# Moving the router rows of the first tiles into attention and reordering TensorE's work beside the top-half search

**Profiler page.** The page is one execution under the profiler, slowest core; times in us unless marked ns, Lnnn a source line. Parts: engine busy times, 40 slices in busy tenths (PEclk is TensorE's granted clock), DMA queues, the critical chain, the costliest instruction groups (busy, mean ns, idle before and its releaser), DMA issues. The chain is left out here.

```text
span 638.1 us, 13116 instructions; the slowest of 8 cores (635.3 to 638.1 us)
## 1 busy us (share of the span) xinstructions
PE 572.5 (90%) x5253; PEld 195.6 (31%) x5253; DVE 520.2 (82%) x629; ACT 452.4 (71%) x935; POOL 94.0 (15%) x172
## 2 busy tenths in 40 slices
PE   4999986687988999999999999999999998998986
PEld 1233422232333223323233233223333332222443
DVE  0355657999789999999999999999999999871456
ACT  1355253354577778878888889899988988998346
POOL 9003223212322010202001010011001002002000
PEclk9999987577899899999999999999999999999779
DMA  8900434310011000000000000000001100000001
GB/s 252 331 4 1 80 62 56 75 31 6 2 26 34 17 6 2 7 1 7 2 2 6 2 2 6 3 2 7 3 1 35 60 2 2 16 2 1 0 1 53
DMA packets 11517, 19.21 MB, mean 30 GB/s; under 512 B 2732, under 2 KB 9432, under 8 KB 11328
## 3 DMA queue, kind: packets, MB, share of 16 engines
q1 hardware_dynamic: 11024, 17.65, 10.8%
q10 hardware_dynamic: 432, 0.72, 0.5%
HBM read 14.67 MB, written 3.59 MB: 29 GB/s over the span
## 5 line engine op out<-in xcount | busy, mean ns | idle before, releaser
L1322 ACT ACTIVATE probs<-scores 128x512 f32<-128x512 f32 (+5 forms) x733 | 352.4, 546 | 90.9 <-PE scores L1371 82.0
L449 DVE TENSOR_REDUCE part_max<-max_scores 128x2 f32<-128x1024 f32 (+3 forms) x378 | 393.0, 1106 | 20.8 <-PE max_scores L376 12.8
L1401 PE MATMUL out_acc<-probs,v_keys 128*32 128x256 f32 (+4 forms) x2704 | 218.8, 396 | 3.7 <-ACT probs L1322 1.3
L376 PE MATMUL max_scores<-k_rows,q_rows 64*128 64x512 bf16 (+5 forms) x784 | 147.4, 377 | 26.8 <-DVE part_max L449 24.7
L1371 PE MATMUL scores<-q_rows,k_rows 64*128 64x512 bf16 (+5 forms) x733 | 148.6, 360 | 4.3 <-ACT probs L1322 3.3
L1401 PEld LDWEIGHTS out_acc<-probs,v_keys 128*32 128x32 f32 (+1 forms) x2704 | 53.8, 108 | 96.4 <-issue 59.1
L1371 PEld LDWEIGHTS scores<-q_rows,k_rows 64*128 64x128 bf16 (+1 forms) x733 | 48.7, 95 | 96.2 <-ACT probs L1322 81.4
L376 PEld LDWEIGHTS max_scores<-k_rows,q_rows 64*128 64x128 bf16 (+1 forms) x784 | 37.7, 95 | 117.6 <-DVE part_max L449 79.3
L1264 POOL TENSOR_SCALAR_AFFINE_SELECT probs<-probs 128x256 f32<-128x256 f32 (+1 forms) x104 | 41.7, 405 | 135.2 <-ACT probs L1322 134.7
L878 DVE TENSOR_TENSOR gated<-gate,image_then_tokens 128x448 f32<-128x448 f32 x36 | 24.0, 710 | 33.7 <-ACT gate L828 29.8
L828 ACT ACTIVATE gate<-max_scores,consts 128x448 f32<-128x448 f32 x36 | 21.1, 632 | 28.8 <-PE max_scores L746 22.6
(11 more groups left out here) (200 smaller groups left out, 368.3 us busy)
## 6 DMA issues: line engine op xcount, KB each, us to landing
image_then_tokens<-in_x SPq DMA_DIRECT2D x4, 754.0 KB, 14.5
image_then_tokens<-in_x SPq DMA_DIRECT2D x4, 580.0 KB, 13.1
q_rows<-q_parts_dram SPq DMA_DIRECT2D x36, 56.0 KB
consts<-in_constants SPq DMA_DIRECT2D x1, 1792.0 KB, 21.3
q_parts_dram<-q_st SPq DMA_DIRECT2D x7, 168.0 KB, 2.8
k_rows<-k_parts_dram SPq DMA_DIRECT2D x36, 28.0 KB
heads_dram<-image_then_tokens SPq DMA_DIRECT2D x40, 18.0 KB
rotated_then_sums<-heads_dram SPq DMA_DIRECT2D x6, 112.0 KB
```

Of the source, the lines that this page charges most:

```text
L376: last = nc.tensor.matmul(x.max_scores[to:to + m, n % M_RING, v, 0:keys], x.q_rows[half(v), g, p, q0:q0 + m], x.k_rows[half(v), g, k0:k0 + ...
L449: nc.vector.tensor_reduce(x.part_max[0:m, u % 2, i, :, p, c], x.max_scores[0:m, n % M_RING, :, 0:keys], AX_X, ALU.max).then_inc(x.max_used, 1)
L1322: nc.scalar.activation(probs[0:keys, k % P_RING, s, o:width[t]], banks[bank_of[n]][0:keys, o:width[t]], ACT.Exp, scale=float(HD) ** -0.5). ...
L1401: last = nc.tensor.matmul(out_acc[VW * s:VW * s + VW, lo:hi], v_keys[0:keys, g, j, v], probs[0:keys, k % P_RING, s, lo:hi], start=(j == 0 ...
```

**Starting point.**

| what | value |
|---|---|
| time, median of 3 runs | 639.97 us (639.83 to 640.48) |
| the profiled execution's own time | 639.92 us |
| span of its slowest core (core 4) | 638.1 us; the eight cores 635.3 to 638.1 us |
| PE busy | 572.5 us, 90% of the span |
| DVE busy | 520.2 us, 82% |
| ACT busy | 452.4 us, 71% |
| granted TensorE clock, mean, core 4 | 0.949 of full speed |

**Computes.**

```python
h = tok(x); h = concat([h, txt], 1)              # tokens of 64 channels
h = h + attention(layernorm(h))                  # 8 query heads, 4 key/value heads, causal
x = layernorm(h)                                 # the final stage begins inside this line
weights = x @ wr + br                            # router: one number a token
_, idx = top_k(weights, s // 2)                  # the top half, less one
sel = x[idx[: k - 1]]
y = (gelu(sel @ w1 + b1) @ w2 + b2) * w_sel      # tanh form of gelu
h = h + scatter(zeros, idx, y) + x
```

**Patch.**

1. The products of the router with the first three tiles (`route`) and the centring of the router's weights leave `finish`. They are issued in attention: `route` behind the first scores of the 9th, 6th and 2nd step from the end, the centred weights with the first projection, the transposes of the router rows behind attention's last outputs. VectorE makes both copies, which ScalarE made before.
2. In `finish`, VectorE writes these router numbers before it takes the inverse of the sums.
3. `LEAD_IN` now holds `first` of tile 0, `second` of tile 0, the first half of `first` of tile 1, and a `turn`. `spread`, the widening of the last tile's inverse deviations (`rstd_wide` on ScalarE, then eight products), moves from ahead of the first count to behind the second, and VectorE's `normalise` from the second round to the third. The low half of the key is made in the second round.
4. `BETWEEN` is dealt out anew. `first` of the last tile stands behind the last count; `turn` of tile 2 behind the ties.
5. ScalarE loads the table of gelu at the start, that of the root behind the square of the last tile, and gelu's again behind the root.

```diff
...
+ROUTES_BEFORE_END = (9, 6, 2)
 SIDES_BEFORE_END = (30, 28, 26, 24, 21, 19, 16, 14, 12)
...
         self.total_ready = sem("total_ready")
+        self.routes = sbuf("first_router_rows", [STRIPS - HALVES, CT])
+        self.centred_weights = sbuf("centred_router_weights", [P, HALVES])
+        self.weights_ready = sem("centred_weights_ready")
+        self.weights_copied = sem("centred_weights_copied")
+        self.routes_ready = sem("first_routes_ready")
+        self.routes_copied = sem("first_routes_copied")
+        self.router_ready = sem("first_routes_turned")
...
         side_ps = max_scores[:, 0, 0, 0:CT]
+        routes_ps = side_ps[0:STRIPS - HALVES]
+        router_ps = max_scores[0:ROWS, 1, 1, 0:STRIPS * RUN].rearrange("p (j s) -> p j s", s=STRIPS)
+        centred_weights_ps = max_scores[:, 1, 1, TILE - HALVES:TILE]
         banks = [scores[:, n] for n in range(S_RING)] + [max_scores[:, 0, 1], max_scores[:, 1, 0]]
...
+        route_at = {len(STEPS) - before: m for m, before in enumerate(ROUTES_BEFORE_END)}
         side_at = {len(STEPS) - before: (n % 3, n // 3) for n, before in enumerate(SIDES_BEFORE_END)}
...
                     nc.vector.tensor_tensor(v, centred[:, m], y, ALU.mult).then_inc(last.normed_ready, 1)
+                dve.wait_ge(last.weights_ready, 1)
+                nc.vector.tensor_copy(last.centred_weights[:], centred_weights_ps).then_inc(last.weights_copied, 1)
...
                 normalise_tile(2)
+                dve.wait_ge(last.routes_ready, CTILES - 1)
+                nc.vector.tensor_copy(last.routes[:], routes_ps).then_inc(last.routes_copied, 1)
...
                         pe.wait_ge(max_used, len(order))
+                        nc.tensor.matmul(centred_weights_ps, const("centre"), const("wr"), start=True, stop=True).then_inc(last.weights_ready, 1)
                     else:
...
                     nc.tensor.matmul(side_ps, const("mean"), square, start=True, stop=True).then_inc(var_ready, 1)
+                def route(m):
+                    if m == 0:
+                        pe.wait_ge(var_copied, CTILES - 1)
+                    pe.wait_ge(last.normed_ready, m + 1)
+                    a = CONST_AT["wr_by_strip"][0] + m * (STRIPS - HALVES)
+                    nc.tensor.matmul(routes_ps, consts[:, a:a + STRIPS - HALVES], deviation[:, m], start=(m == 0), stop=(m == CTILES - 2),
+                                     skip_group_check=True).then_inc(last.routes_ready, 1)
...
                     score_pair(k, 0)
+                    if k in route_at:
+                        route(route_at[k])
                     if k in side_at:
...
                 outputs(len(STEPS) - 1, 1)
-LEAD_IN = [("sums", 3, 0), ("centred_weights", 3, 0), ("early_heads", 3, 0), ("route", 0, 0), ("route", 1, 0), ("project", 3, 0), ("route", 2, 0),
-           ("centre", 3, 0), ("raw", 3, 0), ("variance", 3, 0), ("raw", 3, 1), ("turn_routes", 3, 0), ("first", 0, 0), ("turn", 0, 0),
-           ("first", 0, 1), ("spread", 3, 0)]
-BETWEEN = [[("second", 0, 0)], [("first", 1, 0), ("turn", 0, 1)], [("turn", 1, 0), ("first", 1, 1)], [("first", 2, 0), ("second", 1, 0)],
-           [("first", 2, 1), ("turn", 1, 1)], [("second", 2, 0)], [("turn", 2, 0), ("first", 3, 0)], [("turn", 2, 1), ("first", 3, 1)],
-           [("second", 3, 0), ("turn", 3, 0), ("turn", 3, 1)]]
+                pe.wait_ge(last.routes_copied, 1)
+                for j in range(RUN):
+                    last_turned = nc.tensor.transpose(router_ps[:, j, 0:STRIPS - HALVES], last.routes[:, j:CT:RUN],
+                                                      const("identity")[0:STRIPS - HALVES, 0:STRIPS - HALVES])
+                last_turned.then_inc(last.router_ready, 1)
+LEAD_IN = [("sums", 3, 0), ("first", 0, 0), ("early_heads", 3, 0), ("first", 0, 1), ("project", 3, 0), ("turn", 0, 0),
+           ("centre", 3, 0), ("raw", 3, 0), ("variance", 3, 0), ("raw", 3, 1), ("second", 0, 0), ("first", 1, 0)]
+BETWEEN = [[("turn", 0, 1)], [("spread", 3, 0), ("turn", 1, 0)], [("first", 1, 1)], [("second", 1, 0)],
+           [("first", 2, 0), ("turn", 1, 1)], [("first", 2, 1), ("turn", 2, 0)], [("second", 2, 0)], [("first", 3, 0), ("first", 3, 1)],
+           [("turn", 2, 1), ("second", 3, 0), ("turn", 3, 0), ("turn", 3, 1)]]
 WORK = LEAD_IN + [item for items in BETWEEN for item in items]
...
         sums_inverse = sbuf("last_sums_inverse", [P, CT])
-        centred_weights = sbuf("centred_router_weights", [P, HALVES])
-        routes = sbuf("first_router_rows", [STRIPS - HALVES, CT])
         deviations = sbuf("last_deviations", [ROWS, RUN, HALVES])
...
         var_ps = proj_bank[0:ROWS, 0:RUN * HALVES].rearrange("p (j e) -> p j e", e=HALVES)
-        centred_weights_ps = count_bank[:, TILE - HALVES:TILE]
-        routes_ps = sums_bank[0:STRIPS - HALVES, 0:CT]
         spread_ps = spread_bank[:, 0:CT]
...
         sums_inverted = sem("last_sums_inverted")
-        weights_ready = sem("centred_weights_ready")
-        weights_copied = sem("centred_weights_copied")
-        routes_ready = sem("first_routes_ready")
-        routes_copied = sem("first_routes_copied")
-        router_ready = sem("first_routes_turned")
         heads_ready = sem("last_heads_ready")
...
-                def centre_weights(m, _):
-                    nc.tensor.matmul(centred_weights_ps, const("centre"), const("wr"), start=True, stop=True).then_inc(weights_ready, 1)
                 def early_heads(m, _):
...
                     nc.tensor.matmul(proj_ps, const("wo"), attn[:, m], start=True, stop=False, skip_group_check=True)
-                def route(m, _):
-                    a = CONST_AT["wr_by_strip"][0] + m * (STRIPS - HALVES)
-                    nc.tensor.matmul(routes_ps, consts[:, a:a + STRIPS - HALVES], normed[:, m], start=(m == 0), stop=(m == END - 1),
-                                     skip_group_check=True).then_inc(routes_ready, 1)
-                def turn_routes(m, _):
-                    pe.wait_ge(routes_copied, 1)
-                    for j in range(RUN):
-                        last_product = nc.tensor.transpose(router_ps[:, j, 0:STRIPS - HALVES], routes[:, j:CT:RUN],
-                                                           const("identity")[0:STRIPS - HALVES, 0:STRIPS - HALVES])
-                    last_product.then_inc(router_ready, 1)
...
-                    pe.wait_ge(weights_copied, 1)
+                    pe.wait_ge(last.weights_copied, 1)
                     for j in range(RUN // 2 * part, RUN // 2 * (part + 1)):
-                        last_product = nc.tensor.matmul(router_ps[:, j, STRIPS - HALVES:], h2[:, m, j:CT:RUN], centred_weights[:],
+                        last_product = nc.tensor.matmul(router_ps[:, j, STRIPS - HALVES:], h2[:, m, j:CT:RUN], last.centred_weights[:],
                                                         start=True, stop=True)
...
-                do = {"sums": sums, "centred_weights": centre_weights, "early_heads": early_heads, "route": route,
-                      "turn_routes": turn_routes, "project": project, "centre": centre, "variance": variance,
+                do = {"sums": sums, "early_heads": early_heads,
+                      "project": project, "centre": centre, "variance": variance,
                       "raw": raw_weights, "spread": spread_rstd, "first": first, "second": second, "turn": turn_tile}
...
                 act.wait_ge(last.eps_set, 1)
-                nc.scalar.activation(warm[:], last.eps[:], ACT.Sqrt).then_inc(warmed, 1)
+                nc.scalar.activation(warm[:], last.eps[:], ACT.Gelu_apprx_tanh).then_inc(warmed, 1)
                 act.wait_ge(warmed, 1)
...
                         nc.scalar.activation(square, spread_ps, ACT.Square).then_inc(squared, 1)
-                    elif kind == "centred_weights":
-                        act.wait_ge(weights_ready, 1)
-                        nc.scalar.copy(centred_weights[:], centred_weights_ps).then_inc(weights_copied, 1)
-                    elif kind == "route" and m == END - 1:
-                        act.wait_ge(routes_ready, END)
-                        nc.scalar.copy(routes[:], routes_ps).then_inc(routes_copied, 1)
+                        nc.scalar.activation(warm[:], last.eps[:], ACT.Sqrt).then_inc(warmed, 1)
                     elif kind == "variance":
...
                         copy_turned(m, part)
+                copy_turned(END - 1, 1)
                 scale(END - 1, 0, ROWS)
...
                 link(nc.vector.memset(zeros[:], 0.0))
+                w_of = w[:].rearrange("p (s j) -> p s j", j=RUN)
+                dve.wait_ge(least_set, 1)
+                dve.wait_ge(last.router_ready, 1)
+                link(nc.vector.tensor_scalar(w_of[:, 0:STRIPS - HALVES], router_ps[:, :, 0:STRIPS - HALVES].rearrange("p j s -> p s j"),
+                                             const("br")[0:ROWS], None, ALU.add))
                 dve.wait_ge(sums_ready, 1)
...
```

(9 more changed lines are left out.)

**Estimate beforehand.** Attention's last steps were taken as bound by a ScalarE and TensorE chain, the final stage by flags, count and digit, with TensorE's order delaying the first count. 640.0 - 4.0 (final stage) + 1.3 (attention) = 637.3 us, range 634.8 to 639.8.

**Outcome.** New time over old: 1.0058, so slower.

| what | before | after |
|---|---|---|
| time, median of 15 runs each | 639.97 us | 643.73 us |
| ratio to the kernel before | 1 | 1.0058 (95% interval 1.0043 to 1.0073) |
| span of the slowest core in the profile | 638.1 us | 641.8 us (core 0) |
| spans of the eight cores | 635.3 to 638.1 us | 633.9 to 641.8 us |
| PE busy, slowest core | 572.5 us | 574.2 us |

A forecast was written before the change was run, and what follows sets the result against it.

The forecast's parts named there:

- router products in attention: Attention's last steps: three products of 0.92 us, 2.8 us of TensorE time, charged at 1.3 us since those steps have gaps.
- The gain in the final stage: In `finish`: 4.0 us less, from earlier counts, evener later rounds and TensorE's waits filled with products.
- The first count: Search in `finish`: starts at 606.8 us instead of 609.49, 2.7 us earlier, as the spreading leaves its path.
- the third: Third count of the search in `finish`, at 615.30 us before: comes about 3 us earlier.
- the later rounds: Search in `finish`, after the early counts: evener, worth perhaps 1 us; the last tile's gelu and product keep most of it.
- filling the waits: Start of `finish`: products put into the waits for inverse and projection delay the projection by about 1 us.

**Why the prediction was wrong.**

The forecast was 637.3 us, faster by 2.7 us; the kernel takes 643.73 us, slower by 3.7 us.

**The main cause, which the forecast left out.** The change adds a copy to VectorE's program in attention, of the centred router weights, and puts it ahead of the inverse of the sums for the heads of tile 0. Its source is a product that TensorE issues only when it reaches the first projection, and that projection needs the heads. So VectorE waits for TensorE (4.24 us idle), then TensorE waits for VectorE (3.77 us), where before the heads had been made ready while TensorE was still busy with other steps. With only this copy and its product put in these places in the kernel before, the time was 645.76 us, 1.0083 of the kernel before (1.0055 to 1.011). With the copy moved behind the heads of tiles 0 and 1 in the changed kernel, the time was 639.16 us, 0.9973 (0.9941 to 1.0006), and the stretch from the last row maximum, which stands just ahead of these heads, to the final stage fell from 68.9 to 64.3 us; it is 62.0 us in the kernel before. The forecast priced only the router products in attention, at 1.3 us, and had no term for the two new VectorE instructions, nor for any wait on them. The copy takes 0.16 us: its length did not matter, its place did. The Trainium skill says in "Trainium Architecture — The Big Picture", section "Inside one NeuronCore", that each engine has its own instruction stream and that the engines meet only through semaphores; the trace agrees, with 4.24 us that VectorE spent on one such wait, ahead of an inverse that in the kernel before it had started at once.

**The clock behind the stall.** In the changed kernel, TensorE was busy for 0.46 us of 531 to 535 us on core 0, and its granted clock was 0.50, the level of 1.2 GHz, from 535 to 540 us; eight products that take 0.96 us at full clock took 1.72 us there. All eight cores show it: in the 3 us that begin 9 us after the last row maximum the granted clock was 0.50 to 0.57, where it was 1.00 on every core in the kernel before and with the copy moved. So the wait costs more than its own 3.8 us: 4.6 us by the move of the copy, 5.3 us by adding the copy with its product alone. The Trainium skill describes this in "TensorE: Matmul & The Clock Gate", section "HAM oscillation — how this bites in real kernels", for a kernel that waits for a DMA between its groups of matmuls: the wait throttles the engine, and the next group starts at the low clock. The trace agrees, here for a wait on another engine, with the 0.50 behind the 3.77 us.

**The router products in attention: right.** I charged 1.3 us for three products of 0.92 us. Taking them out saved 1.5 us of attention with the copy moved, where the time fell by 1.4 us (639.16 to 637.78 us). In the changed kernel as it is, it saved 1.4 us of attention, and the time fell by 1.7 us (643.73 to 642.0 us, not measured side by side). That the gaps of the last steps hide the other half of the 2.8 us was the forecast's reason; no run tests it.

**The gain in the final stage: right in kind, in size partly by luck.** I took 4.0 us. The final stage fell from 48.4 to 43.3 us on the median core, and from 48.7 to 44.7 us on the slowest core of each profile. The first count, forecast 2.7 us earlier, came 4.6 us earlier counted from the start of the stage, and the third 6.2 us earlier instead of about 3; part of it was given back later: in the fourth round the second product of tile 1 ran at half clock and took 3.26 us on core 0, the gain was 4.9 us at the eighth count (32.5 us against 37.4 us from the start of the stage), and it was 4.0 us at the end. So the early counts gained about twice what I took, and the later rounds, which I took to gain 1 us more, lost 2.2 us; that both end at 4.0 us on core 0 is in part chance. I had also feared that filling the waits would delay the last tile's projection by 1 us. It came 4.8 us after the start of the stage instead of 5.6 us (601.84 - 597.07 against 594.93 - 589.38), as the clock was 1.00 there, where before it was 0.58 from 589 to 592 us on core 4: the product for the sums, which opens the stage, took 0.99 us instead of 1.76 us.

**A small rest.** Attention is 0.8 us longer even without the router products and with the copy behind the heads of tile 1. The forecast had no term for it. Of this, 0.7 us is already there at the centring product of tile 0, behind the small product for the weights and its copy, and 0.1 us comes at the end of attention, where the transposes now stand; no run takes these parts out one by one.

**The sum on the slowest core.** The time is that of the slowest core, and the profile divides it. Core 0 after against core 4 before: the last row maximum comes 0.4 us earlier (526.94 against 527.37 us), the stretch from there to the final stage is 8.1 us longer (70.13 against 62.01 us), and the final stage is 4.0 us shorter (44.73 against 48.72 us), which gives the +3.7 us of the spans. On the median core the stretch is 6.9 us longer and the span 1.7 us (638.05 against 636.35 us). Core 0 lost 1.3 us more than the others right behind the stall: its clock was still at 0.61 from 539 to 542 us, and the centring product of tile 0 came 14.7 us after the last row maximum, where the other seven cores reached it after 13.4 to 13.5 us; core 1 had its clock at 1.00 from 538 to 541 us. Without the router products three of the eight cores lost about 1.2 us more than the other five in the same place. What decides which cores do is not shown.

**What to carry to other kernels.**

When a diff adds an instruction to an engine that runs in order, read it from the place where it stands: what does it wait for, when does that come, and who needs the instruction right behind it. A product and its copy of 0.16 us, in front of 3.6 us of work (an inverse of 2.94 us and a product of 0.62 us) that another engine waits for, cost 5.3 us here. Copy a result that is needed late behind the work that is needed soon, and when two engines feed each other, check that the new wait does not start the second engine's chain at the very point where the first one needs its end.

**What the runs showed of the hardware.**

The same instructions took 41.1 or 44.7 us in the final stage, on different cores of one execution, and the granted clock separates them. Timelines of the changed kernel with VectorE's copy of the centred weights moved behind the heads of tile 1. Core 0, final stage 44.65 us:

```profile
597.96 1.81 PE L1654 MATMUL max_scores<-consts,image_then_tokens 128*112 128x2 f32 x8
...
599.63 0.97 PE L1661 MATMUL max_scores<-centred_router_weights,image_then_tokens 128*112 128x2 f32 x4
...
600.53 3.25 PE L1693 MATMUL y_ps<-hidden,consts 128*64 128x448 f32 x8
```

Core 1, final stage 41.17 us:

```profile
599.34 1.81 PE L1654 MATMUL max_scores<-consts,image_then_tokens 128*112 128x2 f32 x8
...
601.01 0.97 PE L1661 MATMUL max_scores<-centred_router_weights,image_then_tokens 128*112 128x2 f32 x4
...
601.91 1.72 PE L1693 MATMUL y_ps<-hidden,consts 128*64 128x448 f32 x8
```

And their windows (stretch, length, busy us of PE, PEld, DVE, ACT and POOL with counts, granted clock, DMA share, GB/s), core 0 and then core 1:

```profile
599.00:603.00 4.00, 4.00 (x16) 2.28 (x16) 2.25 (x10) 0.68 (x3) 0.00 (x0) 0.57 0.00 0
...
599.00:603.00 4.00, 3.99 (x20) 3.28 (x22) 1.63 (x6) 2.04 (x4) 0.00 (x0) 1.00 0.00 0
```

Both cores do the same narrow products of 2 columns in the same times; behind them the clock is at its lower level on core 0 (0.57 over the 4 us) and at 1.00 on core 1, and the next product takes 3.25 or 1.72 us. Why they differ is not shown. Three of the eight cores took 41.1 to 41.3 us and five 44.6 to 44.7 us. In the kernel before, all eight lay between 47.5 and 48.7 us. Since the time is that of the slowest core, a gain that only some cores get counts for little: the median core's span is 2.0 us below that of the kernel before in this profile (634.35 against 636.35 us), the slowest core's 1.3 us (636.8 against 638.1 us).

In contrast to this, the stretch from the last row maximum to the final stage took the same time to within 0.05 us on all eight cores of the kernel before and to within 0.02 us with the copy moved. Such an interval prices a small step well: 1.5 us for the router products could be read from one profile of each kernel, where the two ratios of the times, 0.9973 (0.9941 to 1.0006) and 0.9953 (0.9935 to 0.997), overlap.
